# Multiplying h by D on ScalarE as it leaves PSUM, and giving GpSimd 13 of the first chunk's weights instead of 4

### Which function is being tuned?

```python
h = input @ W
a_src = a[:OUT, 0]
a_dst = a[OUT:, 0]
e = jax.nn.leaky_relu((h[:M] @ a_src)[:, None] + (h @ a_dst)[None, :], negative_slope=ALPHA)
valid = (adj[:M] > 0) & (h.sum(axis=1) != 0)[None, :]
att = jax.nn.softmax(jnp.where(valid, e, NEG), axis=1)
att = jnp.where(valid, att, 0.0)
L = valid.sum(axis=1).astype(h.dtype)
top = att.max(axis=1)
attention = jnp.where(att >= THR, att, 0.0) * L[:, None]
attention = jnp.where((top > THR)[:, None], attention, 0.0)
h_prime = attention @ h
return jax.nn.elu(h[:M] + h_prime)
...
x = _layernorm(x + _L0_gnn_ref(x, L0_gnn_W, L0_gnn_a, adj, 8192), axis=-1)
```

### Which lines change?

Of the 16 groups of h, the two that hold the core's own rows are copied and scaled as before. For the other 14, ScalarE no longer makes one copy of 128x512; it makes four activations of 128x128, one per tile, each with that tile's D as the per-partition scale, and writes the scaled values straight to `hD`. GpSimd's 14 multiplications of these groups are gone, ten of them from the stage of the first chunk's weights and four from the start of the products. The list of tiles whose weights GpSimd makes grows from (20, 31, 42, 52) to every fourth tile from 12 to 60, and VectorE leaves those out. TensorE waits for `h_scaled` only at the own rows' groups; the wait for the last `h_copied` ahead of the first product was there before.

```diff
-    POOLED = (20, 31, 42, 52)
+    POOLED = tuple(range(12, 62, 4))
     POOL_LEAD = 5
-    SCALED_FIRST = 12
...
                 pool.wait_ge(h_copied, g + 1)
-                source = h_own if (g + 1) * HB <= NR else hD
-                nc.gpsimd.tensor_tensor(hD[:, tiles, :], source[:, tiles, :],
+                nc.gpsimd.tensor_tensor(hD[:, tiles, :], h_own[:, tiles, :],
                                         D_sb[:, tiles, :].broadcast_to([P, HB, F]), ALU.mult)\
                   .then_inc(h_scaled, 1)
...
-                if j % 3 == 2 and j // 3 < SCALED_FIRST:
+                if j % 3 == 2 and j // 3 < NR // HB:
                     scale_h(j // 3)
...
-                    if c == 0 and j % 4 == 0 and SCALED_FIRST + j // 4 < NH:
-                        scale_h(SCALED_FIRST + j // 4)
...
             def h_copy(g):
                 act.wait_ge(h_done, g + 1)
-                to = h_own if (g + 1) * HB <= NR else hD
-                nc.scalar.copy(to[:, g * HB:(g + 1) * HB, :].rearrange("p t f -> p (t f)"),
-                               h_ps[g % NHB][:, :]).then_inc(h_copied, 1)
+                if (g + 1) * HB <= NR:
+                    nc.scalar.copy(h_own[:, g * HB:(g + 1) * HB, :].rearrange("p t f -> p (t f)"),
+                                   h_ps[g % NHB][:, :]).then_inc(h_copied, 1)
+                    return
+                if g * HB == NR:
+                    act.wait_ge(D_valid, 1)
+                for t in range(HB):
+                    last = nc.scalar.activation(hD[:, g * HB + t, :], h_ps[g % NHB][:, t * F:(t + 1) * F],
+                                                ACT.Copy, scale=D_sb[:, g * HB + t, :])
+                last.then_inc(h_copied, 1)
...
             def products(c, j):
                 wait_kept(pe, c, j)
-                if c == 0 and j % HB == 0:
+                if c == 0 and j % HB == 0 and j < NR:
                     pe.wait_ge(h_scaled, j // HB + 1)
```

### Where does the old version spend its time?

One profiled execution on the slowest core, in us unless ns is written; L12 is line 12 of the kernel. 1 busy time (PEld: TensorE's weight loads), 2 busy tenths in 40 slices (PEclk: granted clock), 3 DMA queues, 4 the chain that ended last, 5 costly groups with the idle time before them and its releaser, 6 DMA issues.

```text
span 233.9 us, 4608 instructions; the slowest of 8 cores (230.2 to 233.9 us)
## 1 busy us (share of the span) xinstructions
PE 197.9 (85%) x1623; PEld 129.6 (55%) x1623; DVE 195.4 (84%) x463; ACT 153.8 (66%) x314; POOL 127.1 (54%) x166
## 2 busy tenths in 40 slices
PE   8698539899986299899999979999999699999900
PEld 7013439766435256566655646665656358888800
DVE  2003799999999999999999899999999776999560
ACT  2012889875777599799999689898999227800020
POOL 1015856997232089878778556676675636900000
PEclk9999967999996569999999999999999979999975
DMA  3998999999399927736754533843400002000100
GB/s 65 288 345 135 151 157 170 166 138 157 57 177 142 170 43 136 137 50 104 128 95 79 91 50 58 137 71 55 88 0 1 0 3 90 1 0 5 65 7 28
DMA packets 6798, 22.46 MB, mean 96 GB/s; under 512 B 1008, under 2 KB 1520, under 8 KB 6768
## 3 DMA queue, kind: packets, MB, share of 16 engines
q0 software_dynamic: 4608, 16.78, 44.4%
q1 hardware_dynamic: 2160, 5.31, 7.2%
HBM read 38.34 MB, written 0.52 MB: 166 GB/s over the span
## 4 chain that ended last, share of the span: by engine, by line
PE 38%; DVE 33%; DMA 9%; issue 7%; POOL 4%; ACT 3%; SPq 2%; DVEq 0%; ACTq 0%
PE acc_ps L1239 34%; DVE q_sb L800 18%; DVE mask L700 7%; DMA q_sb<-in_xT 5%; DMA mask<-in_adjT 5%; POOL q_sb L514 3%; DVE q_sb L811 2%; PE stat_ps L1192 2%; PE stat_ps L1184 2%; ACT branch L604 1%; POOL mask L467 1%; SPq L431 1%; ACT above L643 1%; DVE tau_sb L836 1%; DVE tau_sb L839 1%
## 5 line engine op out<-in xcount | busy, mean ns | idle before, releaser
L1239 PE MATMUL acc_ps<-q_sb,hD 128*128 128x384 f32 (+1 forms) x384 | 123.6, 469 | 3.5 <-DVE q_sb L811 2.0
L604 ACT ACTIVATE branch<-q_sb,b_steep 128x384 bf16<-128x384 f32 (+1 forms) x178 | 95.3, 568 | 22.5 <-DVE q_sb L800 22.1
L514 POOL TENSOR_TENSOR q_sb<-q_sb,above 128x384 f32<-128x384 f32 (+1 forms) x86 | 77.0, 909 | 39.2 <-ACT above L643 38.1
L800 DVE SCALAR_TENSOR_TENSOR q_sb<-rho_ps,b_col,mask 128x384 f32<-128x384 f32 (+1 forms) x188 | 97.0, 558 | 0.2
L1239 PEld LDWEIGHTS acc_ps<-q_sb,hD 128*128 128x128 f32 x384 | 70.3, 193 | 37.8 <-POOL q_sb L514 10.2
L643 ACT ACTIVATE above<-tau_row,E_steep 128x384 bf16<-128x384 f32 (+1 forms) x86 | 49.0, 582 | 1.0 <-POOL q_sb L514 0.2
L1184 PEld LDWEIGHTS stat_ps<-mask_parts,mask 128*128 128x128 bf16 x512 | 29.0, 98 | 35.8 <-ACT branch L604 21.9
L1184 PE MATMUL stat_ps<-mask_parts,mask 128*128 128x7 bf16 (+1 forms) x512 | 31.9, 168 | 16.2 <-ACT branch L604 15.8
L467 POOL DMA_DIRECT2D mask<-in_adjT x32 | 21.2, 672 | 31.0 <-DMA q_sb<-in_xT 15.1
L811 DVE SCALAR_TENSOR_TENSOR q_sb<-tau_ps,E_even,q_sb 128x256 f32<-128x256 f32 (+1 forms) x74 | 35.3, 517 | 1.3 <-ACT tau_row L612 1.3
L700 DVE TENSOR_SCALAR mask<-mask 128x1536 bf16<-128x1536 bf16 (+2 forms) x32 | 29.1, 908 | 1.5 <-DMA mask<-in_adjT 1.5
(11 more groups left out here) (125 smaller groups left out, 111.2 us busy)
## 6 DMA issues: line engine op xcount, KB each, us to landing
mask<-in_adjT POOLq DMA_DIRECT2D x16, 384.0 KB, 8.5
mask<-in_adjT POOLq DMA_DIRECT2D x8, 768.0 KB, 8.1
q_sb<-in_xT SPq DMA_DIRECT2D x8, 512.0 KB, 10.4
mask<-in_adjT POOLq DMA_DIRECT2D x8, 512.0 KB, 5.3
q_sb<-in_x_own SPq DMA_DIRECT2D x1, 512.0 KB, 3.2
out_dram<-q_sb SPq DMA_DIRECT2D x2, 192.0 KB, 2.4
out_dram<-q_sb SPq DMA_DIRECT2D x1, 128.0 KB, 2.5
W_sb<-in_W SPq DMA_DIRECT2D x1, 64.0 KB, 1.9
```

Source lines behind the costliest of these rows:

```text
L514: nc.gpsimd.tensor_tensor(place, place, above[:, m % NB, 0:WIDTHS[c]], ALU.mult)\
L604: nc.scalar.activation(branch[:, n % NV, 0:WIDTHS[c]], weights_of(c, j)[0], ACT.Sigmoid, bias=b_steep[:, j:j + 1], scale=STEEP).then_inc(b ...
L800: nc.vector.scalar_tensor_tensor(out=place, in0=rho_ps[c % 2][:, 0:WIDTHS[c]], scalar=b_col[:, j:j + 1], in1=mask_of(c, j), op0=ALU.max, o ...
L1239: nc.tensor.matmul(acc_ps[c % 2][:, 0:WIDTHS[c]], hD[:, j, :], weights_of(c, j)[0], start=(j == 0), stop=(j == NT - 1)).then_inc(mm_done, 1)
```

### How fast was the old version?

| | |
|---|---|
| time, median of 3 runs | 236.2 us (234.62 to 236.29) |
| profiled execution, own time | 235.68 us |
| its span, slowest core | 233.9 us (cores 230.2 to 233.9) |
| busy over the span: PE, DVE, ACT, POOL | 85%, 84%, 66%, 54% |
| chain that ended last, by engine | PE 38%, DVE 33%, DMA 9%, issue 7%, POOL 4%, ACT 3% |

### What was expected?

VectorE never rests at first; ScalarE was to pace up to about tile 26, then TensorE, full from 50 us. 236.2 less 1.5 (row sums) less 0.3 (products) gave 234.4 us, range 232.3 to 236.8.

### Faster or slower?

The edit cost 0.54% of the run time.

| | before | changed |
|---|---|---|
| time, median of 13 runs | 236.2 us (234.62 to 237.13) | 237.2 us (236.48 to 238.4) |
| ratio | 1 | 1.0054 (1.0029 to 1.0079) |
| first chunk's row sums start, median of the 8 cores of the profiled execution | 71.85 us | 75.25 us |
| last weight load of h starts, the same | 58.9 us | 62.25 us |
| first weight load of the products, the same | 79.35 us | 81.75 us |

A forecast was written before the change was run, and what follows sets the result against it.

The forecast's parts named there:

- VectorE's nine tiles: First chunk's weights: nine tiles moved to GpSimd take 4.9 us off VectorE in a stage of about 46 us, not all arriving.
- ScalarE's added work: First chunk's weights: four activations replace each group's copy, about 1.06 against 0.57 us, adding 6 to 6.9 us over 14 groups.
- The way to a slower kernel: Scaled activations without overlap, over 0.3 us each, add 9 us to ScalarE, delay row sums 2 us: 238.2 us; no own chance.
- nine groups of h before 50 us: First chunk's weights: nine groups fall by 50 us, where ScalarE has only about 3 us of its 10.2 us waiting.
- The row sums come out about 1.5 us earlier: End of first chunk's weights: only the last ten tiles shrink, so row sums come 1.5 us earlier instead of 4.9.
- TensorE, full from 50 us, as the pacer: First chunk's weights: TensorE full from 50 to 60 us and on to its last direct matmul at about 68.4 us; cannot shrink.
- 0.3 us more: Start of the products: without four GpSimd multiplications TensorE runs slightly better, gaining 0.3 us.

### Why was the prediction wrong?

The main cause of the slower time is ScalarE's load. Four 128x128 activations with D as a per-partition scale take 1.19 us a group against 0.57 us for the one 128x512 copy, 8.7 us over 14 groups, in a stage where ScalarE also feeds TensorE. With one unscaled copy a group and all else as changed (D left out of h), the mean span of a core was 0.989 of before instead of 1.005: 1.6%, or 3.6 us, hang on this part. With four unscaled copies a group (0.83 us) it was 0.994. TensorE's clock moves with this load: from 40 to 60 us the granted clock was 0.875 (median core) against 1.00 before, and 0.975 with one copy a group. As an estimate from these rows, 0.125 of 20 us is 2.5 us of full-speed work; no run holds the clock and changes the load alone, so how much of the delay comes through the clock stays open.

Point by point:

- **VectorE's nine tiles, 4.9 us: the size was right, and it was said that they would not all arrive. None of it arrived.** They turned into VectorE's waits: 4.2 us for TensorE's last group of h and 5.0 us for a mask on the slowest core. With ScalarE's half of the change alone, and VectorE making its nine tiles again, the kernel took 1.001 of before, not more than the whole change. Nor does the gain arrive when ScalarE's added load is taken away: with one copy a group and 13 weights on GpSimd the row sums began at 71.95 us (four cores), where they began before (71.85 us), with VectorE still standing 4.3 to 4.5 us for the mask. So the 1.1% by which that kernel beats the one before come from the products, not from VectorE's nine tiles.
- **ScalarE's added work, forecast as 6 to 6.9 us: it was 8.7 us.** This is the term of the sum that was mis-sized. It came from a plain 128x128 copy (0.27 us recorded), which has no scale operand. Measured in place, a plain one takes 0.21 us beside its neighbours and a scaled one 0.30 us. The Trainium skill has this on its page "ScalarE: Activation LUTs", section "What ACT_TABLE_LOAD costs": 186 ns + 0.833 ns a column with immediate operands, about 93 ns more for a pointer operand of one value per partition, and an overlap of about 93 ns between neighbours. For 128 columns that is an estimate of 0.20 us plain and 0.29 us scaled; the traces agree with 0.21 and 0.30. The way to a slower kernel named in the prediction, over 0.3 us each and some 9 us in all, is what happened in size, though it was put at 238.2 us. (The prediction counted nine groups of h before 50 us; in the trace of the kernel before, core 1, eight copies start by then. This changes nothing in its argument.)
- **"The row sums come out about 1.5 us earlier": they came 3.4 us later** (71.85 to 75.25 us, median of eight cores). This is the step that failed. The prediction took TensorE, full from 50 us, as the pacer that hides ScalarE's delay, and kept its last direct matmul (one 384-column matmul that stands for a tile's sigmoid) where it was. It started at 69.35 us instead of 66.0 us (medians). TensorE's queue begins with what ScalarE delivers: ScalarE was full from 40 to 50 us, TensorE had pauses there and then ran at the lower clock for some microseconds (from 46 to 53 us on core 6), and the last weight load of h started at 62.25 us instead of 58.9 us. With one copy a group it started at 59.5 us (four cores). TensorE behind it was just as full as before, so nothing could give this back.
- **What was not seen: GpSimd's late tiles.** Its weights for tiles 48 to 60 stand in one queue with mask loads that wait for row sums; ScalarE waited 2.7 us for one of them. With these four tiles back on VectorE and nothing else altered, the kernel took 0.994 of the changed one (0.9919 to 0.9967), 0.999 of before. The same four cost 0.5% with single copies on ScalarE (0.9891 against 0.9842, on two chips), so this is a second cause of 1.2 to 1.4 us and no result of the first. With the 13 tiles kept but three of them moved ahead of the waiting loads, ScalarE's wait went away and the kernel took 1.0014 of before: better than 1.0047, though the intervals touch, the two were measured on different chips, and the slowest core alone (1.0042 against 1.0054) shows no difference. There VectorE's wait of 5.0 us for the mask of the next chunk ended last. How the rest splits between that mask and GpSimd's own time is not settled.
- **"0.3 us more" at the products: it was about 2.4 us.** From the row sums to the first product took 7.5 us before and takes 6.5 us now, and the products of all chunks 137.9 us instead of 139.25 us (medians of eight cores, first to last weight load). This is why row sums 3.4 us late end as a much smaller loss: these medians leave 1.05 us, over all executions the time grew by 1.3 us, and in the two profiled executions the median core's span by 2.05 us. The time came out nearer to the forecast than its steps: the row sums missed it by 4.9 us one way, the products by 2.1 us the other. The first of these gains is a stall of VectorE: before, the first small operation of the threshold ran into a multiplication of h on GpSimd (timeline of the kernel before, core 1):

```profile
74.77 1.31 DVE L836 TENSOR_TENSOR tau_sb<-sums,rho_col 128x3 f32<-128x3 f32 x1
...
75.00 1.05 POOL L505 TENSOR_TENSOR hD<-hD,D_sb 128x512 f32<-128x512 f32 x1
...
76.11 0.16 DVE L839 TENSOR_TENSOR tau_sb<-tau_sb,sums 128x3 f32<-128x3 f32 x1
```

Three columns took 1.31 us and ended with GpSimd's instruction; on all eight cores it was 1.10 to 1.31 us. In the changed kernel the same operation takes 0.16 us on all eight. Where GpSimd kept both its multiplications of h and 13 weights, with one copy a group on ScalarE, the stall was there again, on this core in the next small operation:

```profile
79.69 1.35 DVE L839 TENSOR_TENSOR tau_sb<-tau_sb,sums 128x3 f32<-128x3 f32 x1
...
79.96 1.05 POOL L505 TENSOR_TENSOR hD<-hD,D_sb 128x512 f32<-128x512 f32 x1
```

That kernel and the one with one copy a group and D left out differ in GpSimd's multiplications, with the waits for them, alone. From the row sums to the first product they took 7.65 and 6.5 us, and the products 138.85 and 137.3 us (medians of the six and four undisturbed cores). So both gains come with the multiplications that are gone. What makes the products themselves shorter is not shown. Three more multiplications of 1.03 to 1.04 us stood between GpSimd's comparisons with tau (from 84.19, 88.99 and 91.73 us on core 1), and TensorE's weight loads waited for GpSimd 8.7 us in the products before and 7.65 us after (medians, 75 to 225 us); but with four unscaled copies a group they waited 8.55 us, and the products took 137.6 us all the same. So these waits do not account for the gain.

### What carries over to other kernels?

Folding a per-partition scale into a copy out of PSUM isn't free when it cuts one wide instruction into four: price it as instructions beside their neighbours, with their operands, and look at the receiving engine's idle time up to the moment where others depend on it, not over the whole stage. An engine that is full behind a pipeline doesn't hide a delay of what feeds it; it only passes it on, and if it is TensorE, look at its granted clock after the pauses too (0.875 against 1.00 here). And work that others wait for doesn't belong behind a load that waits in the same queue.

### What did the runs show of the hardware?

- A VectorE operation on 128x3 values of two SBUF inputs took 1.10 to 1.31 us beside a GpSimd multiplication of 1.05 us, and 0.16 us without it. The Trainium skill, page "SBUF — State Buffer", section "SBUF: two separate sides", states that VectorE and GpSimd take the port pair that they share as an exclusive lock for a whole instruction, two SBUF inputs on VectorE being one of the cases; the trace agrees in that VectorE's operation ends where GpSimd's does (76.08 and 76.05 us, and 81.04 and 81.01 us). The section also has the one that starts first keep the port pair; here VectorE's operation is recorded 0.23 and 0.27 us ahead of GpSimd's and was still the one that took long.
- A plain 128x128 activation out of PSUM is recorded with 332 to 350 ns and one with a per-partition scale with 419 ns, but in a row they take 0.21 and 0.30 us each: a mean duration overstates what each occupies of the engine.
- TensorE's granted clock fell from 1.00 to 0.50 (1.2 GHz) between 45 and 47 us on core 6 of the changed kernel, after the six microseconds from 40 us in which it was busy 4.75, and was back at 1.00 from 53 us. On the slowest core of the kernel before it stayed at 1.00 from 40 to 60 us, with 5.15 us busy in the same six.
